# Attention moved between projections and experts, and expert rows added onto the output by their storing transfers

## The diff under test

Attention runs right behind the projections; its constants and a ring of four blocks of x (xo) take the place of rows of xn already scattered. Each block, x plus spikes, is stored to the output before the experts store anything. Six of the scatters' tiles, the padding rows and ten conversions of expert weights (ATTENTION_PIECES) run beside attention. Scattered rows carry their token's number, first expert and two gate numbers (4 extra columns in place of 2); the gate multiplies the tile as ScalarE takes it from PSUM. GpSimd's indirect store adds onto the output in DRAM. Since a token's two rows may lie in tiles of two experts, a store waits, by counts read into registers (landed), for all stores of tiles of earlier experts. The output has 4 x 128 rows more for padding slots, cut off on return. slot_y, y_tok and xres are gone.

```diff
 # sync
+            for a in range(NB):
+                if a >= 4:
+                    sp.wait_ge(out_done[a % 4], 16 * (a // 4))
+                sp.dma_start(xo[:, a % 4, :, :], x_pairs[:, a, :, :]).then_inc(x_back[a % 4], 16)
...
+                if a == FIRST_ROWS:
+                    sp.wait_ge(s["scattered"], 16 * TOPK * (NT - FREED_MORE))
+                    sp.wait_ge(s["pads_done"], 16 * PC)
+                    sp.wait_ge(s["piece_l"], PIECES - POOL_PIECES)
+                    for j in range(4):
+                        load_tile(j, j)
 # scalar
             def keep_y(j, m, stored):
                 act.wait_ge(s["down_done"], j + 1)
-                if not early(j, 4):
-                    act.wait_ge(y_out[m % 4], 16 * stored)
-                nc.scalar.activation(ey[:, m % 4, :], y_ps[m % 2], ACT.Copy).then_inc(s["ey_done"], 1)
+                act.wait_ge(s["gate_set"], j + 1)
+                act.wait_ge(y_out[m % 4], 16 * (stored + 1) if num(stored) else stored * 16 + 16)
+                nc.scalar.activation(ey[:, m % 4, :], y_ps[m % 2], ACT.Copy, scale=gate[:, m % 4:m % 4 + 1]).then_inc(s["ey_done"], 1)
 # gpsimd
+            for t in range(SCATTERED):
+                pool.wait_ge(s["proj_done"], G3 * (t + LEAD))
+                scatter(t)
...
             for a in range(NB):
                 out_rstd(a)
+                if a < NT - SCATTERED:
+                    scatter(SCATTERED + a)
...
+                if 0 <= a - (NT - SCATTERED) < PC:
+                    scatter_pad(a - (NT - SCATTERED))
...
+            def send(j, counts):
+                pool.wait_ge(s["dest_done"], j + 1)
+                pool.wait_ge(s["ey_done"], j + 1)
+                for r in range(4):
+                    pool.wait_ge(y_out[r], counts[r])
+                pool.indirect_dma_start(out, bass.IndirectOffsetOnAxis(ap=dest[:, j:j + 1], axis=0),
+                                        ey[:, j % 4, :], None, compute_op=ALU.add).then_inc(y_out[j % 4], 16)
+            for u in range(4):
+                pool.wait_ge(out_done[u], 16 * NB // 4)
+            for j in range(SLOT_TILES):
+                if j % 4 == 0:
+                    n = min(4, SLOT_TILES - j)
+                    counts = landings_before(j, n)
+                send(j, counts[j % 4 * 4:j % 4 * 4 + 4])
 # vector
+            def row_places(j, m, loaded):
                 u = m % 4
+                dve.wait_ge(ex_in[u], 16 * loaded)
+                if not early(j, 4):
+                    dve.wait_ge(s["ey_done"], j - 3)
+                v.scalar_tensor_tensor(half_gate[:, u:u + 1], ex[:, u, D + 1:D + 2], cut(owner_f, j, 1), ex[:, u, D + 2:D + 3],
+                                       ALU.is_equal, ALU.mult).then_inc(s["gate_half"], 1)
+                v.tensor_scalar(cut(dest, j, 1), ex[:, u, D:D + 1], last_row[:, u:u + 1], None, ALU.min).then_inc(s["dest_done"], 1)
+                dve.wait_ge(s["gate_half"], j + 1)
+                v.tensor_tensor(gate[:, u:u + 1], half_gate[:, u:u + 1], ex[:, u, D + 3:ROW], ALU.add).then_inc(s["gate_set"], 1)
...
+            for a in range(NB):
+                out_spike(a)
+                if a >= 2:
+                    out_variance(a - 2)
+                if a >= 3:
+                    add_x(a - 3)
+                if a in ATTENTION_PIECES:
+                    piece_lower(ATTENTION_PIECES[a], ATTENTION_PIECES[a])
+                if a >= 2:
+                    spike_out(a - 2)
 # tensor
+            for a in range(NB):
+                if a >= 2:
+                    near_sum(a)
+                rest_of_sum(a)
+                if a >= 1:
+                    turn_o(a - 1)
+                if a >= 2:
+                    project_out(a - 2)
             turn_ex(0, 0, 1)
             turn_ex(1, 1, 1)
+            turn_o(NB - 1)
+            project_out(NB - 2)
             pe.wait_ge(s["pool_piece"], POOL_PIECES)
             pe.wait_ge(s["piece_l"], PIECES - POOL_PIECES)
+            up_proj(0, 0, w4[0])
+            turn_ex(2, 2, 1)
+            project_out(NB - 1)
+            for j in range(1, 4):
                 expert(j, j, 0, w4[j], w4[j - 2])
```

More of the change, by code:

```diff
@@ L30 @@
 PC = PADS // P
-ROW = D + 2
-Y_ROWS = TOPK * B * N + 2 * PADS
+ROW = D + 4
 X_CHUNKS = [(0, 4), (4, 8), (8, 16), (16, 24), (24, NT)]
-YCH = 4
 RG = 4
@@ L43 @@
 WARM = 16
-POOL_PIECES, PIECE_STEP = 8, 5
-LGT_PIECE, BIAS_PIECE, PAD_PIECE, XT_PIECE = 9, 13, 15, 17
+POOL_PIECES = 8
+LGT_PIECE, BIAS_PIECE, RT_PIECE, XT_PIECE = 9, 13, 15, 17
 XT_TILES = NT - RG
-PAD_TILE = 3
-LAG = 3
-LATE = 11
 LEAD = 3
 RING = 4
-FAR_ROWS = 5
+JUNK = 4
+FREED, FREED_MORE = 14, 22
+SCATTERED = 26
+LATE_PIECES = {6 + 3 * k: POOL_PIECES + k for k in range(6)}
+ATTENTION_PIECES = {1 + k: POOL_PIECES + 6 + k for k in range(PIECES - POOL_PIECES - 6)}
+FIRST_ROWS = 14
 def near_blocks(a):
     return [k for k in OFFSETS if 0 <= a + k < NB]
-def expert_blocks(a):
-    n = [min(max(k - LAG, 0) * 4 // 3, NB) for k in (a, a + 1)]
-    return range(*n)
 def spiking_moe(nc, x, w_all, w_first, router, bias, gain, beta, scale, experts, ident, ident_b, toep, far_map, far_pick,
@@ L121, in spiking_moe @@
         rstd = keep("rstd", [P, 2, B])
-        junk = keep("junk", [P, 2 * G3, D], BF16)
-        dest = keep("dest", [P, 4], I32)
+        junk = keep("junk", [P, JUNK, D], BF16)
+        dest = keep("dest", [P, SLOT_TILES], I32)
         far_v = keep("far_v", [P, B * D], BF16)
-        kv = keep("kv", [P, B * KC, P], FP16)
         r_x = ends[base]
         xn = place_in(r_x)("xn", [P, NT, ROW])
-        xres = place_in(r_x)("xres", [P, NT, D])
+        put = place_in(r_x)
+        toep_s = put("toep_s", [P, len(OFFSETS), P], BF16)
+        far_s = put("far_s", [P, NB * P], BF16)
+        o_spk = put("o_spk", [P, 2, B * D], BF16)
+        oT = put("oT", [P, 2, B * KC, P], F32R)
+        kv = put("kv", [P, B * KC, P], FP16)
+        x_more = r_x + FREED * ROW * 4
+        assert (len(OFFSETS) + NB + 2 * KC * B + B * KC) * P * 2 + 2 * B * KC * P * 4 <= FREED * ROW * 4
+        xo = place_in(x_more + (-x_more) % 64)("xo", [P, 4, B, D])
+        assert x_more + 64 + 4 * B * D * 4 <= r_x + FREED_MORE * ROW * 4
         r_w = ends[r_x]
@@ L233, in spiking_moe, with spk @@
         s_ps = [banks[2], banks[3]]
-        o_ps = [part(u, 0).bitcast(BF16) for u in range(2)]
+        o_ps = [part(6 + u, 0).bitcast(BF16) for u in range(2)]
         w_ps = [banks[4], banks[5]]
+        def spk(a):
+            return qT[:, a * B:(a + 1) * B, :]
         names = """vec_in bias_in const_in router_in ident_in scale_in w_in small_in toep_in
@@ L252, in spiking_moe @@
         y_out = [sem(f"y_out{i}") for i in range(4)]
-        y_in = [sem(f"y_in{c}") for c in range(YCH)]
+        x_back = [sem(f"x_back{u}") for u in range(4)]
+        out_done = [sem(f"out_done{u}") for u in range(4)]
         def num(i):
@@ L332, in _, with load_late @@
             loop(sp, POOL_PIECES + 2, 2, lambda n, m: load_piece(n, m % 2), peel=4)
-            for n in range(POOL_PIECES + 2, PIECES):
+            def load_late(n):
                 sp.wait_ge(s["piece_l"], n - 1 - POOL_PIECES)
                 sp.dma_start(ew_f[:, n % 2, :], pieces[:, n]).then_inc(piece_in[n % 2], 16)
+            for n in range(POOL_PIECES + 2, POOL_PIECES + len(LATE_PIECES)):
+                load_late(n)
+            sp.wait_ge(s["scattered_first"], 16 * TOPK * FREED)
+            sp.dma_start(toep_s[:, :, :], toep).then_inc(s["toep_in"], 16)
+            sp.dma_start(far_s[:, :], far_map).then_inc(s["toep_in"], 16)
             def load_tile(j, slot):
@@ L341, in load_tile, with store_block @@
                     sp.wait_ge(s["dest_done"], j - 3)
+                    sp.wait_ge(s["gate_set"], j - 3)
                 sp.dma_start(ex[:, slot, :], entry(slot_x_tiles, j)).then_inc(ex_in[slot], 16)
[L344 to L347, removed]
+            def store_block(a):
+                sp.wait_ge(s["spk_added"], a + 1)
+                sp.dma_start(out_pairs[:, a], xo[:, a % 4, :, :]).then_inc(out_done[a % 4], 16)
+            sp.wait_ge(s["scattered_more"], 16 * TOPK * (FREED_MORE - FREED))
+            for a in range(NB):
+                if a >= 4:
+                    sp.wait_ge(out_done[a % 4], 16 * (a // 4))
+                sp.dma_start(xo[:, a % 4, :, :], x_pairs[:, a, :, :]).then_inc(x_back[a % 4], 16)
+                if a + 1 in ATTENTION_PIECES:
+                    load_late(ATTENTION_PIECES[a + 1])
+                if a >= 3:
+                    store_block(a - 3)
+                if a == FIRST_ROWS:
[4 more added lines that the diff above has]
+                        load_tile(j, j)
+            for a in range(NB - 3, NB):
+                store_block(a)
+            for j in range(4, 8):
                 load_tile(j, j % 4)
[L349 to L352, removed]
             with sp.Fori(0, QUADS - 2) as i:
```

(247 more changed lines are left out.)

190 lines of the change are left out of this document (36 added, 154 removed).

## The program it belongs to

```python
xn = _layernorm(x)
Q = lif(layer_norm(xn @ Wq.T + bq, gq, betaq), 1.0)      # K and V alike; lif(a, b) is 1 where a >= b, else 0
attn = Dh - (q_sum + k_sum.T - 2.0 * qk) + log_pe_bias(N, N)
out = lif((attn * scale) @ V, 0.5)
out = lif(layer_norm(out @ Wo.T + bo, go, betao), 1.0)
scores, expert_idx = top_k(softmax(xn @ router_w.T), 2)   # scores then divided by their sum: the gates
h = xn @ up_proj[e]
out_e = (silu(h[..., :D]) * h[..., D:]) @ down_proj[e]
result = x + out + sum(gate[e] * out_e)
```

## Baseline

| what | value |
|---|---|
| median of 3 runs | 440.08 us (438.5 to 441.35) |
| the profiled execution | 441.35 us, its span 439.5 us |
| mean granted TensorE clock | 0.936 of full |
| TensorE (PE) busy | 367.9 us, 84% of the span |
| VectorE (DVE) busy | 273.7 us, 62% |
| ScalarE (ACT) busy | 229.6 us, 52% |
| GpSimd (POOL) busy | 221.4 us, 50% |
| DMA | 59.39 MB, mean 135 GB/s |

### One profiled run, no edit

One profiled execution on the slowest core, in us unless ns is written; L12 is line 12 of the kernel. 1 busy time (PEld: TensorE's weight loads), 2 busy tenths in 40 slices (PEclk: granted clock), 3 DMA queues, 4 the chain that ended last, 5 costly groups with the idle time before them and its releaser, 6 DMA issues.

```text
span 439.5 us, 8750 instructions
## 1 busy us (share of the span) xinstructions
PE 367.9 (84%) x2421; PEld 298.0 (68%) x2430; DVE 273.7 (62%) x771; ACT 229.6 (52%) x746; POOL 221.4 (50%) x225
## 2 busy tenths in 40 slices
PE   5289977999999308999999999999999998999840
PEld 1123767888888206888888888888888875667630
DVE  5699799888888206544454444554444434579994
ACT  1456754888887304444544455445544434566650
POOL 4637337777777740333333333333333332479983
PEclk9689788999999856999999999999999999999995
DMA  8942013555554231544333344443333313982222
GB/s 254 298 154 87 0 48 122 158 168 155 142 176 150 104 113 32 175 131 120 123 128 120 120 123 126 122 120 120 125 126 120 120 49 138 372 303 98 96 74 95
DMA packets 40577, 59.39 MB, mean 135 GB/s; under 512 B 6310, under 2 KB 27944, under 8 KB 40552
## 3 DMA queue, kind: packets, MB, share of 16 engines
q1 hardware_dynamic: 31712, 38.53, 28.9%
q0 software_dynamic: 6848, 18.70, 11.7%
q10 hardware_dynamic: 1992, 1.85, 1.3%
HBM read 36.18 MB, written 22.89 MB: 134 GB/s over the span
## 4 chain that ended last, share of the span: by engine, by line
PE 54%; DVE 13%; POOL 11%; issue 9%; ACT 6%; DMA 4%; SPq 1%; DVEq 0%; POOLq 0%; ACTq 0%
PE bank L1114 16%; PE bank L1116 14%; PE bank L1115 14%; POOL xres L731 4%; POOL xres L724 3%; DMA xn<-x 3%; PE bank L1238 3%; PE bank L1254 3%; POOL slot_x L690 3%; ACT junk L484 2%; DVE xn L800 2%; DVE xst L778 2%; DVE exT_l L940 2%; ACT gact L526 2%; POOL rstd L716 1%
## 5 line engine op out<-in xcount | busy, mean ns | idle before, releaser
L705 POOL DMA_INDIRECT slot_y<-ey,dest x71 | 68.2, 960 | 138.6 <-ACT ey L542 108.7
L1002 DVE TENSOR_TENSOR hid<-gact,bank 128x256 f32<-128x256 f32 x71 | 29.9, 421 | 77.8 <-ACT gact L526 77.8
L690 POOL DMA_INDIRECT slot_x<-xn,pos x64 | 64.8, 1012 | 20.1 <-issue 15.4
L1114 PE MATMUL bank<-ew,exT_h 128*128 x142 | 63.6, 448 | 5.2 <-DVE exT_l L940 5.1
L526 ACT ACTIVATE gact<-bank 128x256 f32<-128x256 f32 x71 | 27.2, 383 | 65.7 <-PE bank L1116 65.7
L1114 PE MATMUL bank<-w_h,xT_h 128*128 128x256 f32 x192 | 58.7, 306 | 0.1
L1116 PE MATMUL bank<-ew,exT_l 128*128 x142 | 56.8, 400 | 0.0
L1115 PE MATMUL bank<-ew,exT_h 128*128 x142 | 56.8, 400 | 0.0
L1115 PE MATMUL bank<-w_l,xT_h 128*128 128x256 f32 x192 | 56.1, 292 | 0.0
L1116 PE MATMUL bank<-w_h,xT_l 128*128 128x256 f32 x192 | 55.9, 291 | 0.0
L484 ACT ACTIVATE junk<-bank 128x256 bf16<-128x256 f32 x96 | 35.9, 382 | 24.8 <-PE bank L1116 24.0
(11 more groups left out here) (196 smaller groups left out, 917.4 us busy)
## 6 DMA issues: line engine op xcount, KB each, us to landing
ex<-slot_x SPq DMA_DIRECT2D x71, 129.0 KB, 2.0
y_tok<-slot_y SPq DMA_DIRECT2D x8, 1024.0 KB, 13.8
ew_f<-experts SPq DMA_DIRECT2D x24, 256.0 KB, 2.9
xres<-x SPq DMA_DIRECT2D x16, 256.0 KB, 2.8
out<-xres SPq DMA_DIRECT2D x16, 256.0 KB, 2.1
xn<-x SPq DMA_DIRECT2D x6, 512.0 KB, 12.7
slot_y<-ey,dest POOLq DMA_INDIRECT x71, 2.4
xn<-x SPq DMA_DIRECT2D x4, 256.0 KB, 3.8
```

The lines of the kernel that those rows point to most:

```text
L690: pool.indirect_dma_start(slot_x, bass.IndirectOffsetOnAxis(ap=pos[:, k, t:t + 1], axis=0), xn[:, t, :], None).then_inc(s["scattered"], 16)
L705: pool.indirect_dma_start(slot_y, bass.IndirectOffsetOnAxis(ap=dest[:, m % 4:m % 4 + 1], axis=0), ey[:, m % 4, :], None).then_inc(y_out[m ...
L1002: v.tensor_tensor(hid[:, m % 2, :], gact[:, m % 2, :], h_ps[m % 2][:, F:2 * F], ALU.mult).then_inc(s["hid_done"], 1)
L1114: mm(dst, a_h, b_h, start=first, stop=False)
```

## A guess before measuring

The prediction took TensorE to bound the expert stage and nearly attention: projections end at 145 us, 4 us of sums, 58 us of attention to 207, last send at 404, then 1, 2.4 and 3 us give 410 us, between 399 and 426.

## Timing with the edit

New time over old: 1.011, so slower.

The changed kernel takes 445.83 us (median of 10 runs, 442.83 to 446.76) against 440.32 us before: 1.011 of the time, interval 1.008 to 1.014. It is slower by 1.1%, and the forecast of 410 us was wrong. The profiled execution has a span of 443.3 us.

The account below looks back on a forecast made before the run.

Parts of the forecast that it names:

- 58 us of attention, close to its TensorE time: Attention between projections and experts: 58 us, near its TensorE time, putting up_proj of the first tile at 207 us.
- engines with room: Expert stage: new work falls on VectorE, busy 88.01 of 180 us, and GpSimd, busy 62.50 of 180 us.
- Projections end at 145 ... 4 us to build the far sums: Before attention: projections end at 145 us as before, then 4 us for far sums and key-value product.
- From the first expert product to the last send ... 200 us: Expert stage: took 200 us before the change; 3 us leave it, so the last send is at 404 us.
- 3 us of far sums: Between first expert product and last send: 3 us of far sums leave the 200 us measured before.
- 6.4 us from the last send to the end: Kernel's end: 1 us of issue, 2.4 us of landing and 3 us to close after the last send.
- The 21 us hole: Last projection to first expert product, 144.98 to 165.93 us, nearly no TensorE work; attention's 54 us of matmuls would fill it.
- the final adds: Behind attention: final adds and stores, 15 us holding 1.42 us of TensorE work; the change removes the adds.
- The feared other side: Expert stores: adding sends at 3.4 us instead of 2.69 add about 50 us, giving 460 us; slower given 0.05.

## Review

### Why the prediction was wrong

The main cause: moving attention ahead of the experts was worth its time, but ten conversions of expert weights were put beside it in an order that ties VectorE, ScalarE and TensorE into one ring of 5.34 us per block. VectorE's spikes release TensorE's transposes and output projection, these ScalarE's squares, behind them ScalarE makes the upper half of a weight piece, VectorE waits for it to make the lower half, and only then come the next spikes. With the conversions back beside the projections a block took 3.65 us and the kernel 431.38 us instead of 445.83. A second loss of 10.2 us lay at the seam, where attention meets the experts: TensorE stood waiting there for expert tiles to be loaded. With both losses undone (conversions back beside the projections, tiles and padding rows earlier) the kernel took 420.27 us, 20 us less than before the change.

The prediction was a sum of stretches. Measured in the profiled executions:

| stretch, us | predicted | changed kernel | both losses undone |
|---|---|---|---|
| start to the first head product of attention | 149 | 154.8 | 157.3 |
| from there to the first up_proj product | 58 | 76.9 | 54.6 |
| to the last send of expert rows | 197 | 203.5 | 200.3 |
| last send to the end | 6.4 | 8.1 | 8.2 |
| sum | 410 | 443.3 | 420.4 |

- *"58 us of attention, close to its TensorE time": wrong, and the step that failed.* It took 76.9 us, in which TensorE waited 15.3 us for VectorE's spikes and 5.8 us at the seam. The time of a stage was taken from its busiest engine, what was new was said to fall on engines with room, and the conversions, 1.3 us per block on two such engines, were left out of the sum. They cost through order: VectorE waited 28.1 us in all for ScalarE's half of a conversion. With the conversions merely moved ahead in ScalarE's order, the first blocks took 3.65 us with the same work, TensorE busy throughout, and the kernel 435.49 us; later blocks took 5.0 to 5.1 us, since their weights' load then came late, behind a store. With both losses undone attention took 54.6 us, so the TensorE time was the right floor.
- *The seam was given no time: wrong.* The last padding rows were scattered one per block until the end of attention (4.11 us to their release, then 2.06 us to load the first tiles), and tile 4 was loaded only behind the last store of attention's output. TensorE stood still 5.8 and 4.9 us, and from 220 to 244 us its granted clock was 0.84 of full. With the padding rows two per block, the first tiles loaded two blocks earlier and tiles 4 and 5 ahead of the last stores, the waits came to 0.5 us and the kernel took 435.66 us.
- *"Projections end at 145 ... 4 us to build the far sums": too small by 6 us.* They ended at 146.6 and 8 us followed until the first head product, since the last transposes of q, the sums over near and far blocks and the key-value product come one after another there. No run took this apart.
- *"From the first expert product to the last send ... 200 us", less 3 us of far sums: too small by 6.5 us.* It took 203.5 us. In it lie the 4.9 us of standstill at the seam, and some 1.7 us at its end: the last send started 2.4 us after ScalarE's last copy was done, behind two other adding sends, and before the change 0.8 us after it. With both losses undone it took 200.3 us; the rest was not taken apart.
- *6.4 us from the last send to the end: too small by 1.7 us.* The last send landed 3.8 us after its start, and not 2.4 us. But with plain stores, which landed after 2.4 us, the end came 9.6 us behind the last send, so the landing alone does not explain it.
- *The 21 us hole would be filled and the final adds fall away: right.* From the last projection to the first head product there are 8 us, in which TensorE is busy, instead of 21 nearly empty ones to the first expert product, and behind the last send 8.1 us are left of 73.6 (365.9 to 439.5). The sum against the kernel before: 2 us longer projections, 13 saved in the hole, 65.5 saved behind the experts, 76.9 spent on attention and seam, 3.5 more from first product to last send: 4 us slower in the profiled executions.
- *The feared other side, adding transfers that slow the tiles to 3.4 us: it did not come.* Tiles were sent every 2.67 us, though a send took 1.54 us for 0.95 and GpSimd waited 23.8 us in all for earlier rows to land. With plain stores in their place the kernel took 445.19 us. The forecast was missed on a side that it did not name.

The chain of waits pointed at GpSimd, which had waited and then passed the time on. The Trainium skill (Perfetto Trace Analysis, Optimization Strategy) says to find the gaps of the engine that one optimizes for, and to look for the semaphore that each of them waits on and for what updates it. This trace agrees: TensorE's 11 gaps of up to 1.7 us led to VectorE's spike, and VectorE's own gap of 2.57 us to the conversion.

### What to carry to other kernels

When work moves beside a pipelined loop, write down for each engine, in the order of its program, what stands ahead of what, and add up the way around every ring, since an engine at half load can still hold the others: VectorE was busy 34.12 of 65 us when TensorE waited for it. Filler work belongs where nothing that it waits for comes from the same turn of the loop, its loads included: here a weights' load stood in one queue behind the landing of a store. Where two stages meet, look for the last transfer that the second one needs, and issue it before what only the first one finishes.

### What the runs showed of the hardware

An indirect store that adds onto DRAM, of 128 rows of 1 KB, held GpSimd for 1.54 us and landed 3.8 us after its start; the same store without adding took 0.96 and 2.4 us. The Trainium skill (DMA: Bandwidth & Descriptors, Anatomy of one DMA) gives about 2.0 us and the bytes at 436 GB/s, an estimate of 2.3 us for 128 KB: the plain store agrees, and the adding one is 1.5 us above it. While a tile took 2.7 us none of it was on the path; at the end it was, where the last send started 2.4 us after ScalarE's last copy was done, and with plain stores 0.8 us. After the 5.8 us in which TensorE stood still its granted clock was 0.50 of full, 1.2 GHz of 2.4, from 228 to 232 us, and the four transposes of a block took 0.63 us there instead of 0.39.
